# An eight-core transformer block: order of the first weights, the sixth gate and the last weighted values, and the queue of the first loads

**Profiler page.** One profiled execution on the slowest core, in us unless ns is written; L12 is line 12 of the kernel. 1 busy time (PEld: TensorE's weight loads), 2 busy tenths in 40 slices (PEclk: granted clock), 3 DMA queues, 4 the chain that ended last, 5 costly groups with the idle time before them and its releaser, 6 DMA issues.

```text
span 100.7 us, 1774 instructions; the slowest of 8 cores (98.1 to 100.7 us)
## 1 busy us (share of the span) xinstructions
PE 86.6 (86%) x664; PEld 59.7 (59%) x664; DVE 64.0 (64%) x141; ACT 69.5 (69%) x93; POOL 19.8 (20%) x30
## 2 busy tenths in 40 slices
PE   4959899897999999999999899899999969996310
PEld 3726677585888888787866564465555536643010
DVE  2457597987796996695354971576968752645510
ACT  5004389999869577577355999999999969980000
POOL 4044179940059970000000000000000000000000
PEclk9999999999999999999999999999999999999975
DMA  2899995000000405000000055005052352010010
GB/s 85 140 300 306 293 358 195 0 0 7 0 0 3 184 24 208 0 3 0 7 0 0 0 208 208 0 7 208 0 208 88 126 214 99 7 50 8 26 34 5
DMA packets 3692, 9.09 MB, mean 90 GB/s; under 512 B 352, under 2 KB 1248, under 8 KB 3424
## 3 DMA queue, kind: packets, MB, share of 16 engines
q1 hardware_dynamic: 3680, 8.94, 26.6%
HBM read 4.22 MB, written 0.52 MB: 47 GB/s over the span
## 4 chain that ended last, share of the span: by engine, by line
PE 59%; DVE 12%; DMA 10%; ACT 7%; issue 5%; POOL 2%; SPq 0%; DVEq 0%
PE bank L617 30%; PE bank L696 10%; DMA rows<-in_x 5%; DMA mid_hi<-rows 5%; PE bank L678 5%; PE bank L664 4%; ACT probs L517 3%; PE bank L710 3%; DVE hf L266 3%; ACT probs L481 2%; PE bank L632 2%; PE bank L577 2%; PE bank L703 2%; DVE o_tok L357 1%; ACT L455 1%
## 5 line engine op out<-in xcount | busy, mean ns | idle before, releaser
L517 ACT ACTIVATE probs<-bank,shift 128x1024 f32<-128x1024 f32 x32 | 32.9, 1119 | 1.1 <-PE bank L678 0.8
L696 PE MATMUL bank<-probs,v_aug 128*32 128x256 f32 x256 | 16.9, 384 | 0.4
L499 ACT ACTIVATE bank<-bank,small 128x512 f32<-128x512 f32 x16 | 10.6, 660 | 9.6 <-PE bank L617 9.6
L617 PE MATMUL bank<-up_hi,w_hi 128*128 128x512 f32 x32 | 12.9, 402 | 0.3 <-DVE hf L266 0.3
L617 PE MATMUL bank<-mid_hi,w_hi 128*128 128x512 f32 x32 | 13.0, 406 | 0.0
L617 PE MATMUL bank<-mid_lo,w_hi 128*128 128x512 f32 x32 | 12.6, 395 | 0.0
L617 PE MATMUL bank<-up_lo,w_hi 128*128 128x512 f32 x32 | 12.6, 394 | 0.0
L696 PEld LDWEIGHTS bank<-probs,v_aug 128*32 128x32 f32 x256 | 7.1, 109 | 5.3 <-issue 1.1
L285 DVE TENSOR_TENSOR up_lo<-bank,up_hi 128x512 fp32r<-128x512 f32 x8 | 5.5, 690 | 5.5 <-ACT up_hi L508 5.5
L357 DVE STREAM_TRANSPOSE o_tok<-bank 128x512 f32<-128x512 f32 x8 | 5.7, 710 | 3.8 <-PE bank L696 3.8
L560 PE MATMUL bank<-mid_lo 128*128 128x512 f32 x20 | 6.5, 485 | 1.5 <-DVE mid_lo L227 1.5
(11 more groups left out here) (82 smaller groups left out, 142.3 us busy)
## 6 DMA issues: line engine op xcount, KB each, us to landing
raw<-in_weights SPq DMA_DIRECT2D x2, 1024.0 KB, 11.7
mid_hi<-rows SPq DMA_DIRECT2D x4, 512.0 KB, 3.1
xn_hi<-rows SPq DMA_DIRECT2D x2, 512.0 KB, 2.9
xn_lo<-rows SPq DMA_DIRECT2D x2, 512.0 KB, 2.9
rows<-in_x SPq DMA_DIRECT2D x2, 256.0 KB, 4.2
raw<-in_weights SPq DMA_DIRECT2D x1, 512.0 KB, 5.9
y_sum<-in_xT SPq DMA_DIRECT2D x1, 512.0 KB, 10.8
out_T<-y_sum SPq DMA_DIRECT2D x3, 128.0 KB, 2.8
```

Of the source, the lines that this page charges most:

```text
L499: nc.scalar.activation(hidden_bank(n), hidden_bank(n), ACT.Gelu, scale=scales[:, (2 + layer) * KB + b:(2 + layer) * KB + b + 1]).then_inc( ...
L517: nc.scalar.activation(probs[:, n % E_RING, half].rearrange("p g m -> p (g m)"), score_slot(2 * n + half).rearrange("p g n -> p (g n)"), A ...
L617: last = nc.tensor.matmul(hidden_bank(n), w_hi[:, at + i * HID:at + i * HID + P], h[:, u, i], start=(i == 0 and part == 0), stop=(i == KB ...
L696: last = nc.tensor.matmul(out, v_aug[:, s % 2, h, c, g], probs[:, n % E_RING, g // 2, g % 2, c * POS:(c + 1) * POS], start=(c == 0), stop= ...
```

**Starting point.**

| what | value |
|---|---|
| time, median of 3 runs | 101.76 us (101.41 to 102.32) |
| the profiled execution | 102.46 us, with a span of 100.7 us on its slowest core (the others 98.1 to 99.3) |
| TensorE products busy | 86.6 us, 86% of the span |
| ScalarE, VectorE, GpSimd busy | 69.5, 64.0, 19.8 us |
| PE's share of the chain that ended last | 59% (VectorE 12%, DMA 10%, ScalarE 7%) |
| DMA rate from 5 to 8 us | 315 GB/s |
| granted TensorE clock, 0 to 92 us; 92 us to the end | 1.00 of 2.4 GHz; 0.76 |

**Computes.**

```python
xn = _layernorm(x, axis=-1)                       # x: (32, 256, 128)
x = x + attn(xn, wq, bq, wu, bu) + ffn(xn, w1_w, w1_s, ..., w3_w, w3_s)

def attn(x, wq, bq, wu, bu):                      # EMB 128, HEADS 16
    q = jnp.einsum('bse,oe->bso', x, wq) + bq
    qh = q.reshape(HEADS, b, s, hd); kh = qh; vh = qh
    scores = jnp.einsum('hbqd,hbkd->hbqk', qh, kh) * (1.0 / math.sqrt(emb))
    out = jnp.einsum('hbqk,hbkd->hbqd', jax.nn.softmax(scores, axis=-1), vh)
    return jnp.einsum('bse,oe->bso', out.reshape(b, s, emb), wu) + bu

def ffn(x, ...):                                  # 128 -> 512 -> 512 -> 512 -> 128
    h = jax.nn.silu(_tlin(x, w1_w, w1_s)) * _tlin(x, w2_w, w2_s)
    h = gelu(_tlin(h, h1_w, h1_s)); h = gelu(_tlin(h, h2_w, h2_s))   # exact gelu
    return _tlin(h, w3_w, w3_s)
```

**Patch.** ScalarE issues section 0 of the weights and, behind it, the first section of "small"; SyncE issues section 1 right behind the two inputs, and the rest as before, with no wait. ScalarE rounds its half of section 0 ahead of the first high part. GpSimd rounds its half between the two power operations. In an up unit the two products with the high part come first, and the wait for the low part stands behind them. The sixth gate comes ahead of the third low part. The two Q products, and what follows from them, move one hidden unit later. At the end, the weighted values of the last group directly follow those of the group before it, and VectorE treats the last two blocks in pairs of steps.

```diff
             sp.dma_start(x_nat[:, 1], x[1]).then_inc(sem["x_loaded1"], 16)
-            sp.dma_start(mem["small"][:, 0:SMALL_A], io["small"][:, 0:SMALL_A]).then_inc(sem["small_a_loaded"], 16)
-            load_raw(0)
+            load_raw(1)
             sp.dma_start(mem["small"][:, SMALL_A:SMALL], io["small"][:, SMALL_A:SMALL]).then_inc(sem["small_b_loaded"], 16)
-            load_raw(1)
             sp.dma_start(y_sum[:], io["xT"]).then_inc(sem["xT_loaded"], 16)
...
+            power(0)
             round_gate_weights()
+            power(1)
             round_weights(1)
...
-                if k == 4:
+                if k == 5:
                     gated_low(2)
-                if k == 5:
                     gated_low(3)
...
-                if n == 1:
+                if n == 2:
                     add_bias_q(0)
-                if n == 2:
+                if n == 3:
                     add_bias_q(1)
...
-            for s in range(SUBS):
+            for s in range(SUBS - 2):
                 turn_outputs(s)
-                if s + 2 < SUBS:
-                    values_out(s + 2)
+                values_out(s + 2)
                 features_out(s)
...
+            turn_outputs(SUBS - 2)
+            turn_outputs(SUBS - 1)
+            features_out(SUBS - 2)
+            features_out(SUBS - 1)
+            add_attention(SUBS - 2)
+            add_attention(SUBS - 1)
...
             load_table(ACT.Silu)
+            act.dma_start(raw[:, W1:H1], io["weights"][:, W1:H1]).then_inc(sem["raw_loaded0"], 16)
+            act.dma_start(mem["small"][:, 0:SMALL_A], io["small"][:, 0:SMALL_A]).then_inc(sem["small_a_loaded"], 16)
+            round_silu_weights()
             xn_high(0)
-            round_silu_weights()
...
                     pe.wait_ge(sem["xn_hi_done"], u + 1)
-                    pe.wait_ge(sem["xn_lo_done"], u + 1)
...
-                for half, at in enumerate((W1, W2)):
-                    for n, a in enumerate((xn_hi, xn_lo)):
+                for n, a in enumerate((xn_hi, xn_lo)):
+                    if b == 0 and n == 1:
+                        pe.wait_ge(sem["xn_lo_done"], u + 1)
+                    for half, at in enumerate((W1, W2)):
...
-                if n == 1:
+                if n == 2:
                     q_product(0)
-                if n == 2:
+                if n == 3:
                     q_product(1)
...
             weighted_values(GROUPS - 2)
+            weighted_values(GROUPS - 1)
             flip_outputs(SUBS - 2)
+            flip_outputs(SUBS - 1)
             project(SUBS - 2)
-            weighted_values(GROUPS - 1)
-            flip_outputs(SUBS - 1)
             project(SUBS - 1)
```

More of the change, by code:

```diff
@@ L172, in _, with power @@
             pool.wait_ge(sem["const_set"], 1)
-            for u in range(TILES):
+            def power(u):
                 pool.wait_ge(sem["var_ready"], u + 1)
@@ L407, in _ @@
             for n in range(2 * UNITS):
-                if n == 1:
+                if n == 2:
                     add_bias_q(0)
-                if n == 2:
+                if n == 3:
                     add_bias_q(1)
-                if n == 3:
+                if n == 4:
                     judge_weights(0)
-                if n == 4:
+                if n == 5:
                     turn(0)
-                if n == 5:
+                if n == 6:
                     judge_weights(1)
-                if n == 6:
+                if n == 7:
                     turn(1)
```

**Effect.** The kernel now needs 4.4% more time.

The changed kernel took 106.29 us (median, 106.04 to 106.39), the kernel before 101.59 us on the same chip: a ratio of 1.0441, 95% interval 1.0391 to 1.0491. It is 4.7 us slower, outside the predicted range.

What follows compares the result with a forecast made beforehand. TensorE, busy most of the span, was taken to set the end in the middle but to wait at both ends. 101.8 - 1.9 (tail) - 0.7 (Q products) + 2.8 (later first product) + 1.1 (clock) = 103.1 us, range 100.6 to 105.0.

Steps and rivals of the forecast that it cites:

- the 2.8 us for the later first product: Head: the first real product, at 10.58 us before, moves to about 13.4 us because the identity lands late; 2.8 us lost.
- The identity's arrival: Head: the identity, last behind the first weights on ScalarE and sharing engines with SyncE's 1 MB, lands near 11 us.
- What hangs on the arrival: Head: flips wait for the identity, then six warm-up products of 1.62 us, then the first real product; 2.8 us lost.
- The clock: Head: TensorE idles over 4 us before the flips; a fall to 1.2 GHz costs up to 2 us, counted as 1.1.
- The issue from ScalarE: Head: the first weights and the identity leave ScalarE behind its table load, near 2.3 us.
- The tail: End: group 15's weighted values directly follow group 14's, starting near 90.5 instead of 92.55 us; 1.9 us gained.
- The hidden stage: Middle: Q products one hidden unit later save a 0.68 us wait, 0.7 us gained; the earlier sixth gate gains nothing.

**Why the prediction was wrong.**

The main cause of the 4.7 us is that the first weights and the identity, on which all work waits, left the queue in which the later loads stood behind them, and nothing else holds those back. SyncE's 1 MB section and what follows it now share the DMA engines with the two. With two waits added that hold the later loads until those have landed, and nothing else changed, the kernel took 99.41 us (the kernel before 101.26 us on that chip) instead of 106.29 us (101.59 us), and the identity landed 6.3 us after its issue instead of 11.4 us. The prediction had this mechanism and, with a chance of 0.53, the direction, and put the time at 103.1 us. The term of its sum that failed is the 2.8 us for the later first product, which hangs on when the identity arrives: 6.4 us were measured, where the sum had 2.8 us and 1.1 us for the clock.

- **The identity's arrival (mis-sized, the step that failed).** The prediction put it near 11 us: near 8 us with nothing beside it, and on top an equal share by bytes (0.6 MB, 2 us) or an alternation by rows (1 MB, over 3 us). It landed near 13.4 us. The start was right: with the later loads held back it landed at 8.3 us. Too small was what ran beside it. By 13.4 us SyncE's queue had moved 2.16 MB: the inputs (0.5 MB), section 1 (1 MB), the second part of "small" (0.2 MB) and some 0.4 MB of the transposed input. Some 1.6 MB ran beside the two loads instead of 1 MB, since the sum had left out what follows section 1; at the 315 GB/s of the prediction that makes the 5.1 us that were lost. The rate itself was only roughly right: the changed kernel has 215 GB/s from 5 to 8 us and 294 GB/s from 8 to 10.5 us. The chip decided for rows: in a run in which the identity headed its queue, SyncE's queue moved 107 of the profile's packets, nearly all of them single rows, and ScalarE's 112 from 4 to 8 us, 0.82 MB against 0.09 MB. In the changed kernel it was 299 against 267 from 4 to 12 us, and 512 KB and 1 MB of 128 rows each land at 11.8 and 12.2 us. The Trainium skill, "DMA: Bandwidth & Descriptors", section "Queues, rings and completion order", says that each engine goes round the queues that have work, draining a packet (there a group of several descriptors) from one before it turns to the next. By that rule, turns are not weighted by bytes, and the trace agrees with 107 to 112; whether one row or a few are drained per turn these counts don't tell.
- **What hangs on the arrival.** The flips were to move from 7.7 to 11 us and the first real product from 10.6 to 13.4 us, a loss of 2.8 us. The flips start at 13.52 and the first real product at 16.99 us, a loss of 6.4 us, of which the cold clock is a part. That the six warm-up products then stand on the path was right: they took 2.91 us between the flips and the first real product.
- **The clock (right, sized a little low).** The prediction weighed a fall to 1.2 GHz after four idle microseconds at 1.1 us, up to 2. TensorE stood still from 7.7 to 13.5 us, the granted clock fell to 0.50 on the way and returned at about 18 us. With TensorE kept busy by 24 more warm-up products the clock stayed at 1.00 and the way from the flips to the hidden stage shrank from 12.1 to 10.8 us, so 1.3 us were the clock's; with a warm-up of 4 such products and 12 in FP32 it shrank by 1.9 us. Over all eight cores that way is 11.7 to 12.9 us with the fallen clock, 10.2 to 10.8 us and 10.1 to 10.2 us with the two warm-ups. Little of this shows against the kernel before (11.55 us for the same way), probably because there the rounded weights came late (0.49 us of waiting in front of the first real product) and the second input was still being normalised; this was not tested by itself. The Trainium skill, "TensorE: Matmul & The Clock Gate", section "What's actually happening", says that the hardware gates the clock by how busy the engine has recently been. By that rule a long idle wait for a load costs again in slower products behind it, and the trace agrees.
- **The issue from ScalarE (wrong, of no weight).** The two loads were thought to leave behind the table load, near 2.3 us. They left at 1.57 and 2.02 us, while the table load ran from 0.73 to 2.01 us.
- **The tail (right).** 1.9 us were forecast for the last weighted values in one piece, and 7.77 - 5.85 = 1.9 us were gained.
- **The hidden stage (half right).** 0.7 us were forecast from the later Q products, none from the sixth gate. In the slowest cores it took 54.23 - 19.26 = 35.0 us from the first hidden unit's start to the last one's end before, and 60.07 - 25.60 = 34.5 us after: 0.5 us. But the wait for the Q product, from which the 0.7 us were read, was not there on every core before. Four of the eight cores took 34.2 to 34.3 us already, and after the change all take 34.4 to 34.5 us, so most of the gain was the slowest core's own. With the late loads and the old order all eight cores took 35.0 to 35.1 us: there the new order is worth between 0.6 and 0.7 us.

The parts add up. With the new orders but the old loads the kernel took 99.36 us, 1.9 us less than before on that chip, as much as the tail alone gained. With the new loads alone it took 108.06 us, 6.8 us more. Together that makes 4.9 us, and the change cost 4.7 us. Had the arrival been put at 13.4 us and the rest been left, the first real product would have been at 13.4 + 2.4 = 15.8 us, a loss of 5.2 us, and the sum of the prediction 101.8 - 1.9 - 0.7 + 5.2 + 1.1 = 105.5 us. The 0.8 us that are left to 106.29 us are close to the 0.7 us forecast for the hidden stage, most of which the cores did not have to give; the clock was sized 0.2 us or more too low, and the starting time was 0.2 us too high.

Two things stay open. The small difference between the two good kernels, held loads from ScalarE (99.41 us) and all loads from SyncE in the old order (99.36 us), can't be told apart from noise. And all the later loads were held together, so what each of them costs, section 1, the second part of "small" or the transposed input, was not measured.

**What to carry to other kernels.**

A second queue is no express lane: the transfers on the two queues here took turns by rows, about evenly, so a small urgent load beside a bulk load of long rows got a small share of the bytes. Either put the urgent loads first on the same queue, or hold the bulk until they have landed; both kept the gain of the other changes here. A hold must not be longer than needed: the held section was waited for in its turn (1.4 us in the slowest core). When a load feeds the first real work, count every row that can take a turn before its last one, and add what the idle TensorE's clock will cost behind it. When one core's trace shows a wait, look at the other cores before counting it as a gain.

**What the runs showed of the hardware that was not expected.**

- 73 KB at the head of their own queue took 8.3 us to land beside SyncE's loads; behind 512 KB, with SyncE's later loads held back, they took 6.3 us.
- The granted-clock column stood at 1.00 from the start of every span, though the first warm-up products ran at the pace of 0.50 (0.63 us each in the changed kernel, against 0.40 us at full clock). Only the durations showed the slow start.
- ScalarE's queue issues a DMA while its table load is still under way (1.57 us, in a table load from 0.73 to 2.01 us).
- With 24 more warm-up products the slowest core's span fell by 2.2 us but the loss against the kernel before stayed the same (4.70 and 4.65 us), since the device time beyond the span rose from 1.8 to 3.6 us and more in all four runs. With 4 products of the same kind and 12 in FP32 instead it stayed at 1.8 to 1.9 us. What the extra time is stays open; the span alone would have told a gain that wasn't there.
